# Moving expert products, gate transposes, layer-norm moments and attention scores in the instruction orders of a fused attention and mixture-of-experts kernel

**Trace summary.** How to read it: one execution, slowest core, us unless ns; L and a number is a source line. 1 busy time by engine, 2 the same in 40 slices (tenths; PEclk the granted TensorE clock), 3 DMA queues, 4 the chain that set the end, 5 groups by cost and what they waited for, 6 DMA issues and landing times.

```text
span 122.1 us, 1511 instructions
## 1 busy us (share of the span) xinstructions
PE 109.3 (90%) x435; PEld 66.5 (54%) x436; DVE 91.3 (75%) x215; ACT 58.9 (48%) x107; POOL 35.6 (29%) x55
## 2 busy tenths in 40 slices
PE   6998795799959999799991999999999999999990
PEld 2453231547528477477640756567666667666640
DVE  0594739983999879447998757487898787887882
ACT  4136699273536824889397282142662252332310
POOL 1245999479993005980000000000300000000000
PEclk9999999769999999999999589999999999999999
DMA  2779940000000775612200059523435331000002
GB/s 75 251 216 336 347 139 0 5 3 0 0 3 11 223 271 228 187 43 86 86 0 0 13 210 246 141 72 109 117 106 193 135 106 32 0 0 0 0 0 86
DMA packets 8551, 12.44 MB, mean 102 GB/s; under 512 B 1072, under 2 KB 3904, under 8 KB 8544
## 3 DMA queue, kind: packets, MB, share of 16 engines
q1 hardware_dynamic: 8256, 12.05, 31.5%
q10 hardware_dynamic: 288, 0.32, 0.8%
HBM read 11.77 MB, written 0.59 MB: 101 GB/s over the span
## 4 chain that ended last, share of the span: by engine, by line
PE 60%; DVE 17%; ACT 6%; POOL 5%; issue 5%; DMA 3%; DVEq 0%; ACTq 0%; POOLq 0%
PE bank L1045 17%; PE bank L1005 10%; PE bank L1006 9%; PE bank L1009 9%; DMA x_sb<-in_x 3%; PE bank L852 3%; DVE mx L457 3%; POOL mxd L331 2%; ACT ge L767 2%; PE bank L881 2%; PE bank L997 2%; DVE pg L592 2%; PE bank L920 2%; PE bank L893 1%; PE bank L985 1%
## 5 line engine op out<-in xcount | busy, mean ns | idle before, releaser
L767 ACT ACTIVATE ge<-bank,b_sb 128x512 f32<-128x512 f32 x32 | 21.6, 684 | 31.2 <-PE bank L1009 31.2
L1005 PE MATMUL bank<-xh,w1h 128*128 128x512 f32 x64 | 35.3, 552 | 0.9 <-ACT ge L767 0.9
L1045 PE MATMUL bank<-sg,w_sb 128*128 128x512 f32 x62 | 31.9, 602 | 0.0
L1006 PE MATMUL bank<-xh,w1l 128*128 128x512 f32 x64 | 25.9, 405 | 0.0
L579 DVE TENSOR_SCALAR bt<-bank,b1p 128x512 f32<-128x512 f32 x25 | 18.7, 749 | 9.5 <-PE bank L1009 9.5
L1009 PE MATMUL bank<-xlo,w1h 128*128 128x512 f32 x64 | 25.8, 403 | 0.0
L606 DVE SCALAR_TENSOR_TENSOR sg<-ge,pg 128x512 f32<-128x512 f32 x31 | 21.6, 698 | 2.0 <-ACT ge L767 1.8
L1005 PEld LDWEIGHTS bank<-xh,w1h 128*128 128x128 f32 x64 | 12.3, 193 | 9.9 <-DVE bt L579 3.4
L1006 PEld LDWEIGHTS bank<-xh,w1l 128*128 128x128 f32 x64 | 12.3, 193 | 6.4 <-issue 5.0
L596 DVE SCALAR_TENSOR_TENSOR pg<-bt,gates 128x512 f32<-128x512 f32 x23 | 15.7, 683 | 0.0
L1045 PEld LDWEIGHTS bank<-sg,w_sb 128*128 128x128 f32 x62 | 11.9, 193 | 4.4 <-issue 1.7
(11 more groups left out here) (110 smaller groups left out, 126.2 us busy)
## 6 DMA issues: line engine op xcount, KB each, us to landing
gates<-gate_rows SPq DMA_DIRECT2D x29, 256.0 KB, 3.6
w_sb<-in_w SPq DMA_DIRECT2D x4, 512.0 KB, 5.6
w_sb<-in_w SPq DMA_DIRECT2D x4, 256.0 KB, 5.9
x_sb<-in_x SPq DMA_DIRECT2D x2, 256.0 KB, 3.9
out<-o_sb SPq DMA_DIRECT2D x1, 256.0 KB, 3.5
out<-o_sb SPq DMA_DIRECT2D x2, 128.0 KB, 1.8
cx<-in_ctx ACTq DMA_DIRECT2D x1, 160.0 KB, 3.8
pk<-in_first ACTq DMA_DIRECT2D x1, 148.5 KB, 4.3
```

What stands on the lines that cost most here:

```text
L767: nc.scalar.activation(ge[n % NS][:], HA[n % 2][:], ACT.Gelu_apprx_sigmoid, bias=b1_sb[:, n % E:n % E + 1]).then_inc(ge_made, 1)
L1005: nc.tensor.matmul(dst[:], high, xh[:, b], start=True, stop=False)
L1006: nc.tensor.matmul(dst[:], low, xh[:, b], start=False, stop=False)
L1045: nc.tensor.matmul(ACC[b][:], w2_sb[:, e], sg[n % NS][:], start=False, stop=last, skip_group_check=True).then_inc(down_done, 1)
```

**Old kernel.**

| | before |
|---|---|
| device time, median of 3 runs | 123.72 us (122.09 to 123.74) |
| profiled execution, its own time | 123.97 us |
| its span, first to last instruction | 122.1 us |
| mean granted TensorE clock | 0.972 of full |
| TensorE (PE) busy | 109.3 us (90%) |
| VectorE (DVE) busy | 91.3 us (75%) |
| ScalarE (ACT) busy | 58.9 us (48%) |
| GpSimd (POOL) busy | 35.6 us (29%) |
| granted clock, 20 to 28 us | 0.79 |
| granted clock, 66 to 70.5 us | 0.66 |
| granted clock, 78 to 116 us | 1.00, PE busy 38.00 of 38.00 us |
| chain that ended last | PE 60%, DVE 17%, ACT 6%, POOL 5%, issue 5%, DMA 3% |

**Task.**

```python
# x (2, 512, 128), context (2, 32, 96), all float32
x = x + attention(layernorm(x), context)      # 16 heads of 8, 32 keys; q, k, v and out projections with biases
# mixture of experts, 16 experts, the best 4 of each token, over xf = layernorm(x)
xn = xf * rsqrt(mean(xf * xf) + EPS) * norm_scale
vals, idx = top_k(xn @ wg + bg, 4)
gate_full = einsum('tke,tk->te', one_hot(idx, 16), softmax(vals))
h = einsum('th,ehd->etd', xn, w1) + b1[:, None, :]
a = minimum(h[..., ::2], 7.0)
b = clip(h[..., 1::2], -7.0, 7.0)
s = a * sigmoid(1.702 * a) * (b + 1.0)
y = einsum('eti,eih->eth', s, w2) + b2[:, None, :]
x = x + xf + einsum('eth,te->th', y, gate_full)
```

**Patch.** In TensorE's list, `up(2)` stands ahead of batch 0's `spread_gates(0)` and `transpose_gates(0)`, `transpose_gates(1)` stands behind steps 12 and 13, and `scores(1)` stands ahead of `shift(2)` and `shift(3)`. ScalarE's list follows: its copy of batch 1's gates stands behind step 13, `bases(0)` ahead of that step. In VectorE's list `moments` is split from `variances`: the statistics of batch 1's first two tiles stand ahead of `normalise(0)`, the other two and their variances ahead of `keys(0)`. No arithmetic changes.

```diff
@@ -415,11 +415,13 @@
 
         @block.vector
         def _(dve):
-            def moments(i):
-                b, lo, hi = NORM_STEPS[i]
+            def moments(b, lo, hi):
                 dve.wait_ge(x_in[b], 16)
                 for t in range(lo, hi):
                     nc.vector.bn_stats(stats[:, b, t], x_sb[:, b, t]).then_inc(stats_made, 1)
+
+            def variances(i):
+                b, lo, hi = NORM_STEPS[i]
                 for t in range(lo, hi):
                     dve.wait_ge(stats_made, b * T + t + 1)
                     nc.vector.bn_aggr(mv[:, b, t], stats[:, b, t]).then_inc(mv_made, 1)
@@ -613,12 +615,16 @@
                 gated(n)
 
             nc.vector.memset(warm[:], 0.0).then_inc(warm_set, 1)
-            moments(0)
-            moments(1)
+            moments(0, 0, 2)
+            variances(0)
+            moments(0, 2, 4)
+            variances(1)
+            moments(1, 0, 2)
             normalise(0)
             normalise(1)
+            moments(1, 2, 4)
+            variances(2)
             keys(0)
-            moments(2)
             keys(1)
             value_blocks()
             for n in range(G):
@@ -822,12 +828,12 @@
             nc.scalar.preload_act_table(ACT.Exp)
             choice(1)
             nc.scalar.preload_act_table(ACT.Gelu_apprx_sigmoid)
-            for n in range(9, 12):
+            for n in range(9, 13):
                 step(n)
+            bases(0)
+            step(13)
             gates(1)
-            step(12)
-            bases(0)
-            for n in range(13, 16):
+            for n in range(14, 16):
                 step(n)
             base_out(0)
             for n in range(16, 18):
@@ -1070,9 +1076,10 @@
             warm_up(1, 6)
             shift(0)
             queries(2)
-            for n in range(1, G):
-                shift(n)
+            shift(1)
             scores(1)
+            shift(2)
+            shift(3)
             for g in range(G):
                 denominator(0, g)
             for g in range(G):
@@ -1100,9 +1107,9 @@
                 denominator(1, g)
             for g in range(G):
                 values(1, g)
+            up(2)
             spread_gates(0)
             transpose_gates(0)
-            up(2)
             spread_gates(1)
             spread_gates(2)
             up(3)
@@ -1119,10 +1126,10 @@
             for n in range(9, 12):
                 up(n)
                 down(n - 3)
-            transpose_gates(1)
             for n in range(12, 14):
                 up(n)
                 down(n - 3)
+            transpose_gates(1)
             transpose_base(0)
             up(14)
             down(11)
```

**Outcome.** New time over old: 0.963, so faster.

The changed kernel takes 118.78 us (median of 10 runs, 118.30 to 118.87) against 123.57 us for the kernel before on the same chip (122.09 to 123.90). The ratio is 0.963, with a 95% interval from 0.960 to 0.967: 4 to 5 us faster. The profiled execution of the changed kernel took 118.74 us, its span is 117.0 us (122.1 before), and its mean granted clock is 1.00 (0.972 before).

A forecast was written before the change was run, and what follows sets the result against it. TensorE, without idle time from 78 us, was taken to bound the kernel, so earlier arrival there ends it earlier. Terms 3.9 + 0.75 + 0.6, 5.25 us, less 0.25 for waits that reopen; forecast 118.5 us, range 117.0 to 120.5.

The forecast's parts named there:

- TensorE's wait for the gates: At batch 1's gate transposes: TensorE idle 2.45 us; two steps moved ahead remove it, 3.9 us together with the clock's fall.
- the clock would fall behind the wait: Step after batch 1's gate transposes: granted clock 0.66, matmuls 0.63 us against 0.40, some 1.5 us over seven products.
- ready to run in the wait: Two steps moved ahead of batch 1's gate transposes: inputs done by about 66 us, the steps lasting 4.5 us.
- The third expert's products in the first wait: Batch 0's gates: six matmuls, 1.4 us, fill a 1.38 us wait; less about 0.65 for the gate copy, 0.75 us.
- The start: Batch 1's scores and maxima, up to the attention output: about 0.9 us gained, some 0.25 taken back by statistics, 0.6 us.
- Putting batch 1's scores ahead of two shifts: Scores began at 16.09 us though queries were ready at 15.21; the maxima that follow gain about 0.9 us.
- little left over: Shifts 2 and 3, put behind batch 1's scores, come later with little left over; no size of their own given.
- The moments: Two statistics ahead of the first normalisation, about 0.5 us in a wait of 0.2, take back some 0.25 us.
- waits that reopen: A deduction of 0.25 us from the summed gain, tied to no named place in the kernel.
- The gates of batch 1 would land 2.5 us ahead of use: Batch 1's gates leave some 2 us later than before; their broadcasts still land about 2.5 us ahead of step 16.
- The strongest way to a smaller gain: Batch 1's gate rows late for step 16, or clock falling elsewhere: about 3 us returned, 121.7 us; within 2% given 0.07.

**Why the prediction was right, and which terms were off.**

The prediction was 118.5 us with a range of 117.0 to 120.5; the kernel took 118.78 us, from 123.57, ratio 0.963.

**The main cause** is the new place of batch 1's gate transposes, behind two steps of expert products instead of ahead of them. Made alone, this move brought the kernel to 119.70 us. On the same chip the kernel before took 122.30 us in runs whose mean granted clock was at least 0.984, and 123.90 us in those at 0.970 to 0.972, in which the clock falls behind the wait. With this move alone taken out of the whole change, the kernel took 122.57 us, and the wait of 2.46 us was back in the trace. So the move gives 2.6 us in the one kind of run and 4.2 in the other, and all the rest of the change gives 1.0.

**That TensorE's wait for the gates was on the path** was right. Behind it TensorE was busy without a gap to the end, so what was taken out there came off the end in full. The trace before brackets 2.45 us of idle time, and slightly more than that was won: from the last product ahead of the transposes to the transposes it was 3.47 us before (63.44 to 66.91) and 0.85 us after (66.98 to 67.83), 2.62 us less. Steps 12 and 13 were ready to run in the wait, as forecast: no idle time stands before or between them in the trace.

**That the clock would fall behind the wait** was counted at 1.5 us as certain, from one trace in which the matmuls behind the wait took 0.63 us instead of 0.40. The size is right: 1.6 us between the two groups of runs, and 1.59 us between the trace before and that of the filled wait, from the gate transposes to step 15. But the fall is not certain. In 38 further runs of the kernel before, 14 were at 0.969 to 0.972; in the main comparison, where no clocks were recorded for the kernel before, 7 of 10 took 123.45 us or more. Filling the wait with 11 idle products, with nothing moved, took the kernel to 122.34 us with no run near 0.97, so the wait does cause the fall. Without the wait it did not come: the 12 runs of the changed kernel have clocks of 0.996 to 1.00 and lie within 0.65 us. The term is 2.6 us always and 1.6 us more in the runs that fell, and where both come it is 4.2, not 3.9.

**The third expert's products in the first wait** were forecast at 0.75 us and gave 0.50, the second spread of gates 1.84 us behind the first instead of 2.34. The products take 1.50 us out of the place between the two; 0.76 come back as the wait for the gate copy, and the last 0.24 because the four small transposes ahead of it no longer overlap with matmuls: the next product used to start 0.36 us after them, and now their whole 0.60 us counts. The prediction reckoned with about 0.65 of these 1.00 us.

**The start** was forecast at 0.6 us and gave 0.40 at the gates of batch 0; they came 0.50 us sooner, but the input had landed 0.10 sooner. Putting batch 1's scores ahead of two shifts was forecast to move VectorE's maxima 0.9 us sooner, and they came 0.81 sooner, 0.71 when counted from the input. But the shifts put behind the scores hold up the exponentials and denominators, for which VectorE then waits 0.19 us, so 0.51 us reached the residual; the forecast had "little left over" for this. With TensorE's clock now at 1.00 in that stretch, six idle products there last 1.46 us instead of 2.25, and the first expert matmul started 0.86 us sooner. (The clock there is 1.00 in all four kept traces with the scores moved and 0.79 in all four without; but 15 of 38 runs of the kernel before have a mean of 0.996 or more, so it can stay up without the move.) At the gates only 0.50 of it was left, since a small VectorE subtraction had to wait for GpSimd (below). The moments, forecast to cost 0.25 us, cost 0.10: with them alone put back the first residual sum came 17.92 us after VectorE's first statistics instead of 18.02, and the kernel took 118.57 us.

**The sum** came nearer than its terms. The forecast was 3.9, 0.75 and 0.6 us, less 0.25 for waits that reopen, 5.0 in all; the traces give 4.2, 0.5 and 0.4, and 0.1 from the input. The largest term was too small and the two others too large by about as much, and that they cancel is luck. From the 123.72 us on record before, 5.0 us lead to 118.7 and not to the 118.5 that was forecast, which leaves the deduction of 0.25 out. That the gain was 4.8 us is luck of another kind: that median before came from runs that mostly took 123.4 us or more, and against 122.30 us, the median of the runs without the fall, the gain is 3.5.

**The gates of batch 1 would land 2.5 us ahead of use**, and they did: the first broadcast was issued at 70.64 us and landed 3.5 us later, at 74.1, and the product that needs it ran at 76.65. The gates were written to DRAM 0.9 us later than before (69.07 against 68.16), not 2 us, because all ahead of them came 1.0 us sooner. The steps that use them come 5.2 us sooner, so the move used up slack that was there. By this reckoning one more step of 2.27 us would leave 0.3; that wasn't tried.

The strongest way to a smaller gain, late gate rows or a clock that falls elsewhere, did not happen: VectorE's waits from 64 to 90 us name TensorE and ScalarE and no DMA, and the granted clock is 1.00 in every stretch of the changed kernel's trace.

**What to carry to other kernels.**

A fixed instruction list that waits for a small result should hold large independent work ahead of the wait, as long as the slack of whatever is fed by that result allows it; here two steps of 2.27 us went in front of 2.45 us of waiting and 2.5 us of slack were left. An idle stretch of TensorE can be paid for twice, once as idle time and once by a lower clock behind it, and a clock loss seen in one profile has to be counted over many runs before it is put into a sum. Where times fall in two groups, compare group with group: putting the third expert's products first gained 0.2 to 0.6 us within the groups, while the medians of all runs showed a loss of 0.2. And traces of two runs are better compared from the moment at which the input has landed: here that moved by up to 0.3 us, more than some of the effects looked for.

**What the runs showed of the hardware that was not expected.**

**The clock after a wait differs from run to run.** Behind a wait of 2.46 us the trace of the changed kernel with its gate transposes put back shows matmuls of 0.39 us. Behind one of 2.45 us the trace of the kernel before has them at 0.63 us, starting 0.42 us apart (68.55, 68.97). The Trainium skill, page "TensorE: Matmul & The Clock Gate", section "Wait — 56ns, not 53.3ns?", gives 426.7 ns from start to start at 1.2 GHz for 512 columns, and 215.7 ns at 2.4 GHz. By that figure the slow row ran at the lower level, with which the trace agrees. The fast rows are 0.23 to 0.24 us apart (66.44, 66.67, 66.91), a little more than the page's figure; the measurement decides.

**Not every fall costs.** Three kept traces at a mean clock of 0.986 have the clock at 0.79 from 20 to 28 us and at 1.00 behind the gates, and such runs took as long as others: with the gate transposes moved alone, 119.59, 119.74 and 119.78 us at 0.986 and 119.66 us at 1.00; with the wait filled, 122.09 to 122.33 us at 0.986 in four of five runs and 122.34 us at 1.00. Much of TensorE's work in that stretch is idle products. Why the rest of the loss does not reach the end is not shown by a pair of runs that differ in this alone.

**A small VectorE instruction ends with a GpSimd one, and this ate a gain.** Before the gates are weighed, VectorE subtracts the row maximum from the top values, 128x16 elements, both inputs in SBUF. In batch 1, with GpSimd idle, that takes 0.18 us. In batch 0 GpSimd is splitting weights, and the subtraction ended within 0.04 us of a split in all eight traces. The changed kernel, VectorE and then GpSimd:

```profile
30.62 0.64 DVE L546 TENSOR_TENSOR td<-top 128x16 f32<-128x16 f32 x1
...
59.16 0.18 DVE L546 TENSOR_TENSOR td<-top 128x16 f32<-128x16 f32 x1
```

```profile
28.43 2.80 POOL L349 TENSOR_TENSOR w1l<-w_sb,w1h 128x256 fp32r<-128x256 f32 x4
31.18 1.04 POOL L360 TENSOR_TENSOR r<-v2a,half 128x4 f32<-128x4 f32 x1
```

The kernel before, in the same order:

```profile
31.46 0.31 DVE L544 TENSOR_TENSOR td<-top 128x16 f32<-128x16 f32 x1
```

```profile
28.25 3.49 POOL L349 TENSOR_TENSOR w1l<-w_sb,w1h 128x256 fp32r<-128x256 f32 x5
```

It starts 0.84 us sooner and ends only 0.51 us sooner, 31.26 against 31.77 us, in each case 0.03 us after the last split (31.23 and 31.74). The gates follow this end. In the trace with the wait for batch 1's gates filled by idle products, where nothing was moved at this place, logits that were ready 0.30 us sooner (30.20 against 30.50) gave gates at 35.20 us, as before: the subtraction took 0.64 us. The Trainium skill, page "SBUF — State Buffer", section "Who interferes with whom", says that a VectorE instruction with two SBUF inputs contends with a GpSimd instruction that reads SBUF, and that the port pair they share is an exclusive lock. These rows agree. No run here took the splits away from that place, so how much lies behind it is open.
